# Attention with top-32: the projections of a pair of heads dealt over six stages, all behind the value products

**Trace summary.** One profiled execution on the slowest core, in us unless ns is written; L12 is line 12 of the kernel. 1 busy time (PEld: TensorE's weight loads), 2 busy tenths in 40 slices (PEclk: granted clock), 3 DMA queues, 4 the chain that ended last, 5 costly groups with the idle time before them and its releaser, 6 DMA issues. The chain is left out here.

```text
span 2829.8 us, 69141 instructions
## 1 busy us (share of the span) xinstructions
PE 2601.6 (92%) x25812; PEld 1826.6 (65%) x25812; DVE 2108.9 (75%) x7733; ACT 2042.8 (72%) x3132; POOL 118.1 (4%) x268
## 2 busy tenths in 40 slices
PE   6999999999999999999999999999999997666865
PEld 3666666666666666666666666666666666444543
DVE  4877877777777778877777787777787776865555
ACT  4888888888888888888888888888888887223322
POOL 0000000000000000000000000000000000000000
PEclk9999999999999999999999999999999999678988
DMA  2000000020000000200000001100000001000000
GB/s 86 8 10 8 8 8 8 8 67 8 8 8 4 8 8 6 67 8 8 6 8 8 8 8 38 38 8 8 8 8 8 8 5 49 18 1 5 4 4 4
DMA packets 43883, 42.39 MB, mean 15 GB/s; under 512 B 24033, under 2 KB 38529, under 8 KB 43649
## 3 DMA queue, kind: packets, MB, share of 16 engines
q1 hardware_dynamic: 43648, 40.18, 4.8%
HBM read 39.12 MB, written 1.05 MB: 14 GB/s over the span
## 5 line engine op out<-in xcount | busy, mean ns | idle before, releaser
L366 DVE MAX8 cand<-scores 128x8 f32<-128x128 f32 x4096 | 832.4, 277 | 146.5 <-issue 145.2
L410 DVE SCALAR_TENSOR_TENSOR probs<-scores,top,probs 128x1024 f32<-128x1024 f32 x512 | 654.9, 1307 | 283.4 <-POOLq L313 283.4
L481 ACT ACTIVATE scores<-ring 128x1024 f32<-128x1024 f32 x512 | 525.6, 1028 | 111.3 <-PE ring L642 108.5
L505 ACT ACTIVATE probs<-scores,neg_max 128x1024 f32<-128x1024 f32 x512 | 590.9, 1160 | 0.5 <-DVE neg_max L386 0.5
L642 PE MATMUL ring<-keys,q_x 64*128 64x512 f32 x2048 | 565.7, 630 | 7.7 <-issue 5.8
L481 ACT ACTIVATE pt<-ring 128x1024 f32<-128x1024 f32 x512 | 529.2, 1035 | 1.1 <-PE ring L657 1.1
L657 PEld LDWEIGHTS ring<-ident,probs 64*128 64x128 f32 x8192 | 324.3, 139 | 316.4 <-issue 316.2
L665 PE MATMUL o_acc<-pt,values 128*64 128x128 f32 x8192 | 503.5, 276 | 0.0
L611 PEld LDWEIGHTS ring<-wv_x,ctx_sb 128*128 128x128 f32 x4096 | 469.5, 192 | 43.8 <-issue 30.4
L611 PE MATMUL ring<-wv_x,ctx_sb 128*128 128x128 f32 x4096 | 488.0, 278 | 8.2 <-ACT pt L481 8.0
L603 PE MATMUL ring<-ctx_sb,wk_x 128*128 128x512 f32 x1024 | 474.6, 606 | 19.2 <-ACT pt L481 12.1
(11 more groups left out here) (178 smaller groups left out, 1560.7 us busy)
## 6 DMA issues: line engine op xcount, KB each, us to landing
ctx_sb<-ctx_t SPq DMA_DIRECT2D x16, 1024.0 KB, 5.2
wq_x<-w_pack SPq DMA_DIRECT2D x32, 128.0 KB, 2.3
wk_x<-w_pack SPq DMA_DIRECT2D x32, 128.0 KB, 2.2
wv_x<-w_pack SPq DMA_DIRECT2D x32, 128.0 KB, 2.2
wo_x<-w_out SPq DMA_DIRECT2D x32, 128.0 KB, 2.0
x_sb<-x SPq DMA_DIRECT2D x1, 1024.0 KB, 5.8
out<-x_out SPq DMA_DIRECT2D x8, 128.0 KB, 1.7
gate_in<-w_gate SPq DMA_DIRECT2D x1, 768.0 KB, 6.1
```

Of the source, the lines that this page charges most:

```text
L366: last = dve.max(cand[:, h, head, 8 * k:8 * k + 8], scores[:, h, head, k * GRP:(k + 1) * GRP])
L410: dve.scalar_tensor_tensor(out=probs[:, head, chunk], in0=scores[:, par, head, chunk], scalar=top[:, par, head, TOPK - 1:TOPK], in1=probs[ ...
L481: return act.activation(dst, src, ACT.Copy)
L505: act.activation(probs[:, head, chunk], scores[:, par, head, chunk], ACT.Exp, bias=neg_max[:, par, head:head + 1], scale=float(D) ** -0.5, ...
```

**Timings so far.**

| what | value |
|---|---|
| median of 3 runs | 2835.16 us |
| profiled execution, its own time | 2831.68 us |
| its span | 2829.8 us |
| PE busy | 2601.6 us, 92% |
| DVE busy | 2108.9 us, 75% |
| ACT busy | 2042.8 us, 72% |
| stretch 1000 to 1073: PE busy, DVE, ACT | 71.31, 57.00, 59.25 us of 73, granted clock 1.00 |
| the same for 2400 to 2830 (behind the cross attention) | 290.82, 263.14, 118.83 us of 430, granted clock 0.79 |
| one turn of the pair loop (a first score of h = 1 starts at 1000.74, the next at 1074.41) | 73.67 us |

**Reference program.**

```python
# B=4 batches, T=256 queries, S=4096 keys, DM=256, H=16 heads of D=64, all float32
def cross(x, ctx, mask, Wq, Wk, Wv, Wo, inv_temp):      # x is layer-normed
    q, k, v = heads(x @ Wq) * inv_temp, heads(ctx @ Wk), heads(ctx @ Wv)
    scores = where(mask, q @ k.T / 8, -inf)              # per head: 256 x 4096
    full = softmax(scores)
    threshold = top_k(scores, 32)[0][..., -1:]
    sparse = full * (scores >= threshold)
    sparse = sparse / (sum(sparse) + 1e-8)
    return (sparse @ v) @ Wo                             # summed over the heads
x = x + cross(...); x = x + self_attention(...); x = x + ffn(...)
```

**Change tried.** The dealing of K, V and X over the stages becomes one table, EXTRA; all of them stand behind the value products of their stage. In h = 0, V3 and K2 are in stage 0, X and K3 in stage 1, and stages 2 and 3 have none; in h = 1, each stage has what it had. EXPS gives a number of exponentials ahead of each extra and one behind the last. On DVE the window's own keeps become 0 and 1 (ahead of chunk 4), 2 (chunk 5), 3 (chunk 6), and four are left to the window after: 4 and 5 behind `largest`, 6 and 7 ahead of chunk 2. The explicit wait of the scores on the copies of K2 and K3 stays only for the first pair.

```diff
--- before.py
+++ after.py
@@ -33,7 +33,7 @@
 RUN = 512
 RUNS = B * S // RUN
 SLOW = 2048
-EARLY = 5
+EARLY = 4
 MASKED = -1.0e30
 LOWEST = -3.0e38
 EPS = 1e-5
@@ -49,28 +49,23 @@
 
 
 
-FORE = {(0, 0): (("V", 0, 3),), (0, 1): (("K", 0, 2), ("X", 0, 0)), (0, 2): (("K", 0, 3),),
-        (1, 2): (("K", 1, 0),), (1, 3): (("K", 1, 1), ("V", 1, 2))}
-AFT = {(1, 0): (("V", 1, 0),), (1, 1): (("X", 1, 0), ("V", 1, 1))}
-
-
-def fore_at(h, stage):
-
-
-    return FORE.get((h, stage), ())
-
-
-def aft_at(h, stage):
-
-    return AFT.get((h, stage), ())
-
-
-
-
-
-EXPS = (((1, 1), (1, 2), (1, 1), (1, 0)), ((2, 0), (2, 0), (1, 1), (1, 1)))
-
-KEEPS = {4: (0,), 5: (1,), 6: (2, 3, 4)}
+EXTRA = {(0, 0): (("V", 0, 3), ("K", 0, 2)), (0, 1): (("X", 0, 0), ("K", 0, 3)),
+         (1, 0): (("V", 1, 0),), (1, 1): (("X", 1, 0), ("V", 1, 1)), (1, 2): (("K", 1, 0),),
+         (1, 3): (("V", 1, 2), ("K", 1, 1))}
+
+
+def extras_at(h, stage):
+
+
+    return EXTRA.get((h, stage), ())
+
+
+
+
+
+EXPS = (((2, 2, 0), (1, 1, 0), (1,), (1,)), ((2, 0), (1, 1, 0), (2, 0), (2, 0, 0)))
+
+KEEPS = {4: (0, 1), 5: (2,), 6: (3,)}
 
 
 def use_there(g, use):
@@ -93,7 +88,7 @@
         for stage in range(STEPS // 2):
             for s in (2 * stage, 2 * stage + 1):
                 uses += [("S", h, s), ("T", h, s)]
-            uses += fore_at(h, stage) + aft_at(h, stage)
+            uses += extras_at(h, stage)
     return uses
 
 
@@ -449,10 +444,11 @@
             if unit_there(g, h, 1):
                 largest(1 - h)
             if unit_there(g, h, 2):
-                keep(w - 2, h, EARLY)
+                for e in (EARLY, EARLY + 1):
+                    keep(w - 2, h, e)
             for c in range(STEPS):
                 if c == 2 and unit_there(g, h, 2):
-                    for e in range(EARLY + 1, 8):
+                    for e in range(EARLY + 2, 8):
                         keep(w - 2, h, e)
                     inverse(w - 2, h)
                 if unit_there(g, h, 1):
@@ -542,28 +538,24 @@
                         act.wait_ge(ring_full, at(g, use) + 1)
                         copy(pt[:, c % 4, :].rearrange("p (n a q) -> p a n q", a=2, q=D),
                              ring[slot_of(g, use)][:].rearrange("p (a n q) -> p a n q", a=2, q=D)).then_inc(ring_free, 1)
-                fore, aft = EXPS[h][stage]
-                done = sum(n + k for n, k in EXPS[h][:stage])
-                if unit_there(g, h, 1):
-                    for e in range(done, done + fore):
-                        exponentials(w - 1, 1 - h, e)
-                for use in fore_at(h, stage) + aft_at(h, stage):
-                    if not there(g, use):
+                done = sum(sum(n) for n in EXPS[h][:stage])
+                for i, use in enumerate(extras_at(h, stage) + (None,)):
+                    if unit_there(g, h, 1):
+                        for e in range(done, done + EXPS[h][stage][i]):
+                            exponentials(w - 1, 1 - h, e)
+                    done += EXPS[h][stage][i]
+                    if not use or not there(g, use):
                         continue
                     kind, _, n = use
                     if kind == "X":
                         mixed(g, h)
+                        continue
+                    act.wait_ge(ring_full, at(g, use) + 1)
+                    src = ring[slot_of(g, use)][:]
+                    if kind == "K":
+                        copy(keys[:, n * WIDE_CH:(n + 1) * WIDE_CH], src).then_inc(ring_free, 1)
                     else:
-                        act.wait_ge(ring_full, at(g, use) + 1)
-                        src = ring[slot_of(g, use)][:]
-                        if kind == "K":
-                            copy(keys[:, n * WIDE_CH:(n + 1) * WIDE_CH], src).then_inc(ring_free, 1)
-                        else:
-                            copy(values[:, n * 8:(n + 1) * 8, :].rearrange("p a d -> p (a d)"), src)\
-                                .then_inc(ring_free, 1)
-                if unit_there(g, h, 1):
-                    for e in range(done + fore, done + fore + aft):
-                        exponentials(w - 1, 1 - h, e)
+                        copy(values[:, n * 8:(n + 1) * 8, :].rearrange("p a d -> p (a d)"), src).then_inc(ring_free, 1)
 
         for g in range(2):
             for h in range(2):
@@ -718,7 +710,7 @@
                     use = ("S", h, s)
                     if there(g, use):
                         begin(g, use)
-                        if h == 0 and s in (4, 6):
+                        if isinstance(g, int) and g == 0 and h == 0 and s in (4, 6):
                             pe.wait_ge(ring_free, at(g, ("K", 0, s // 2)) + 1)
                         score(g, h, s, slot_of(g, use), with_mask).then_inc(ring_full, 1)
                     use = ("T", h, s)
@@ -728,13 +720,11 @@
                         pe.wait_ge(masked, 8 * (w + back) + 2 * (c // 2) + 2)
                         pe.sem_inc(turn_begun, 1)
                         turn(c, slot_of(g, use)).then_inc(ring_full, 1)
-                for use in fore_at(h, stage):
-                    further(g, h, use)
                 if unit_there(g, h, 2):
                     for c in (2 * stage, 2 * stage + 1):
                         pe.wait_ge(ring_free, turned_use(g, h, c) + 1)
                         multiply(h, c).then_inc(pv_done, 1)
-                for use in aft_at(h, stage):
+                for use in extras_at(h, stage):
                     further(g, h, use)
 
         def all_pairs(with_mask):
```

**Effect.** Change in run time: -1.5%.

| | before | after |
|---|---|---|
| median | 2833.84 us (4 runs) | 2787.83 us (4 runs, 2785.00 to 2802.73) |
| profiled execution, its span | 2829.8 us | 2786.2 us |
| PE, DVE, ACT busy | 92%, 75%, 72% | 93%, 75%, 74% |
| ratio, 95% interval | | 0.9847 [0.9809, 0.9885] |

The kernel is 46 us faster by the medians; the ratio puts it at 1.5%.

What follows compares the result with a forecast made beforehand. PE was taken to bound the pair loop, waiting only for ACT. Saving 2.2 us less 0.5 us gives 1.7 us a turn, times some 31 turns 53 us, so 2782 us; predicted 2784 us, between 2758 and 2820.

Steps and rivals of the forecast that it cites:

- waits saved: Pair loop: PE's waits for copies by ACT go, 1.45 us a turn on record, up to 2.2 us in all.
- a new wait: PE's h = 1 window: a turn waits for DVE's masked chunk, about 0.3 to 0.6 us a turn, 0.5 in the sum.
- the limit in the loop: Pair loop: PE sets the time, busy 71.31 of 73 us at full granted clock, waiting only for ACT.
- short gaps beside the recorded waits: PE at each K and V: some 0.1 to 0.2 us each, also to go, making up to 2.2 us a turn.
- value products ahead of each K and V: Each stage with K or V: about 1.9 us of PE work during which ACT makes the copy, removing the wait.
- K3 behind X: h = 0: 3.7 us of PE work after X keeps its exponentials from delaying a copy; one turn had waited 0.78 us.
- The search: DVE in PE's h = 1 window: was to start 1.9 us into it instead of 0.9.
- end 1.5 us later in its window: X in h = 0 on PE: was to finish about 1.5 us later, with settle on DVE following by 3.8 us.
- a second keep of 1.2 us: DVE behind the search: 1.2 us more work, which with 1.0 us of later start uses up 2.0 us of slack.

**Why the prediction was right, and where its terms were off.**

The main cause of the 46 us: PE sets the length of a turn of the pair loop, and the change removes every recorded wait of PE for a copy by ACT, by the new dealing with its exponentials and the placement behind the value products together. Before it those waits took 29.5 us between 500 and 2000 us of the trace; after it, none. A turn went from 73.67 to 72.09 us, and some 31 turns of 1.58 us make 49 us, of which the median shows 46.

The forecast was 2.2 us of waits saved less 0.5 us of a new wait, 1.7 us a turn; measured were 2.38 less 0.80, 1.58 us a turn. The mechanism held. That the sum came so close is partly luck: the saving was put 0.18 us too low and the new wait 0.3 us too low, and the two errors work against each other.

**What bounds the kernel.** The prediction read PE as the limit in the loop, busy for 71.31 of 73 us at granted clock 1.00 and waiting only for ACT. That held. With X of h = 0 (X is the mixed step that makes the queries, the output projection and a flag) moved to the front of stage 0 on top of the change, a turn takes 71.29 us with PE busy for 71.29 us, and the kernel 2760.35 us: in the loop nothing but PE is left to shorten there.

**The waits that go.** The forecast was up to 2.2 us a turn, 1.45 us on record and the rest in short gaps beside the recorded waits. A gap is taken here from the start of the operation before to the operation's own start, less what that is where nothing disturbs it (0.62 us from a turn to what follows, 0.91 us from scores to a turn). The gaps ahead of V3 and K2, the one behind X, and those ahead of K3, K0 and K1 are then 0.35 + 0.30 + 0.95 + 0.20 + 0.26 + 0.18 = 2.24 us in one turn of before. Two of them with their recorded part, in the trace of before:

```profile
1042.93 0.69 PE L657 MATMUL ring<-ident,probs 64*128 64x64 f32 x16
1043.90 3.84 PE L611 MATMUL ring<-wv_x,ctx_sb 128*128 128x128 f32 x32 [0.28 <-ACT pt L481]
...
1051.93 0.69 PE L657 MATMUL ring<-ident,probs 64*128 64x64 f32 x16
1052.85 3.69 PE L603 MATMUL ring<-ctx_sb,wk_x 128*128 128x512 f32 x8 [0.23 <-ACT pt L481]
```

The kernel with all of them gone and no new wait (the one with X at the front) has a turn that is 73.67 - 71.29 = 2.38 us shorter, so the larger figure was the right one. The 0.14 us beyond the gaps fit K and V back to back: such a pair takes 7.20 us to the start of what follows (1014.22 to 1021.42 in the kernel after), where V and K take 3.77 and 3.63 us apart (1058.17 to 1061.94, 1005.70 to 1009.33), and the change has two such pairs a turn where before had one (K1 and V2, 1031.46 to 1038.66). That is 0.20 us, of which 0.06 us is lost around the turn behind V1.

**Why it takes the parts together.** The prediction gave the two reasons, value products ahead of each K and V and K3 behind X, but did not say what each is worth alone. The dealing over the stages, with the exponentials that fit it (and the new keeps), carries most of the gain: some 41 of the 46 us are there without the placement. The placement by itself loses. With every K, V and X behind the value products but the stages and exponentials as before, the kernel took 2999.09 us (1.059 times before): exponentials behind the last copy push back the next copy of scores, 0.78 us of wait in three stages of a turn, scores directly behind K3 wait 1.11 us for the copy of the keys that they read, and those behind X wait for X's copies. With the exponentials ahead of the last copy as well, the ratio was 1.0004 [0.9981, 1.0027]; only the waits behind K3 and X were left, 1.1 us each a turn, and they ate the gain. The new dealing moves K3 a stage ahead of its reader and puts 3.7 us of K3 between X and the next scores. With the dealing and the exponentials of the change but the projections ahead of the value products where they had been, it was 2792.02 us, 4 us more than with the whole change, which is within the intervals of the two ratios (0.9857 and 0.9847). There the small waits for a turned chunk were back, 0.97 us a turn, but X of h = 0 ended 17.2 us into its window (1022.52 to 1039.67) instead of 18.5 (1021.42 to 1039.95), and of the delay for DVE's keep 0.09 us was left instead of 0.81. So the placement takes some 1.0 us a turn away and brings 0.7 us of the new wait: a turn of 72.09 us against 72.33.

ACT's own times bear this out: a copy of 128x1024 took 1.02 us, and one followed another every 0.90 to 0.92 us, so a stage's four copies and one exponential fill the 4.9 us of a stage in which PE has no projection (1049.57 to 1054.46 in the kernel after, without a pause of ACT). By the Trainium skill (ScalarE: Activation LUTs, What ACT_TABLE_LOAD costs) an ACTIVATE with immediate scale and bias takes 186 ns and 0.833 ns an element and back-to-back ones overlap by about 93 ns; that gives an estimate of 1.04 us for such a copy and 0.95 us from one to the next, and the trace is 0.02 to 0.05 us below both.

**The wait that comes.** Forecast: 0.3 to 0.6 us a turn for a masked chunk in h = 1, because X of h = 0 ends later and DVE with it. The wait is there and in the right place, but larger: 0.64 us on record and 0.81 us of delay. The search was forecast 1.9 us into the window and started at 1.95. The mis-sized term lies behind that: from the start of the search to the keep behind it passed 5.84 us (1055.23 to 1061.07) where the same stretch of before has 5.46 (1001.60 to 1007.06), with a pause of 0.50 us inside it, and the turn began 0.16 us behind the end of the keep's last instruction. That pause stands in the h = 1 search of every turn from 500 to 2000 us of the kernel after; what makes it was not found.

One step on the way was mis-sized too. X of h = 0 was to end 1.5 us later in its window; it ended 1.07 us later (18.53 us in, against 17.46). The larger part is that PE itself got faster: its h = 0 window is 31.86 us long instead of 33.85, by the waits and gaps that went (1.80 us) and by K2 standing directly behind V3 (0.20 us). The first scores of that window and the end of X in the kernel after, then the first scores of the windows h = 0 and h = 1 before:

```profile
1021.42 1.13 PE L634 MATMUL ring<-keys,q_x 64*128 64x512 f32 x4
...
1039.25 0.70 PE L684 MATMUL ring<-wo_x,oT 64*128 64x256 f32 x4
```

```profile
1040.56 1.13 PE L642 MATMUL ring<-keys,q_x 64*128 64x512 f32 x4
...
1074.41 1.13 PE L642 MATMUL ring<-keys,q_x 64*128 64x512 f32 x4
```

So the keep behind `settle`, which follows X by 3.8 us in both, starts 9.53 us ahead of the h = 1 window instead of 12.59, 3.06 us less. From it to the end of the keep that PE needs DVE takes 19.80 us, and took 20.19 before (1061.82 to 1082.01, a turn of 73.67 us behind 1008.34), so that end comes 2.67 us later in the window, against 2.01 us of slack: 0.66 us, and with the 0.16 us above the delay that was measured.

**A cause named beside it that isn't one.** The prediction added a second keep of 1.2 us behind the search to the late start. As a sum that is sound, since the start at 1.9 us already has one keep less ahead of the search; as a cause of its own it is not. With the keeps dealt as before, only one stands there, and the kernel took 2793.29 us with a wait of 0.76 us where the change has 0.64: the search starts 1.7 us later instead. Both kernels run the same work between `settle` and the keep that PE needs, in 19.8 and 19.7 us with 0.4 and 0.5 us of pause. What moves its end is its beginning, and that follows X: with X at the front of stage 0 the wait was gone, and the time fell by 27 us to 2760.35, against 25 expected from 31 times 0.8.

**What remains open.** 31 turns times 1.58 us are 3 us more than the medians show, and 5 us more than the two traces do up to the end of the cross attention (2392.0 against 2348.0 us). Of these 2.9 us are in two pauses of PE at its ends: one near the end is 4.09 us in the trace after and 2.58 us before, another, for the first flags, 3.21 us and 1.78 us. The second comes with the new dealing over the stages: it is 3.2 us as well with the keeps dealt as before and with the projections ahead of the value products, and 1.78 us with the old dealing though placement and exponentials were changed. The first was 3.18 us with the projections ahead and under 1 us with X at the front of stage 0; what sets it is not shown.

**What to carry to other kernels.**

Where one engine fills a small ring and another empties it in order, read the ring as a schedule of both: ask for every use which copy it waits for, what the emptying engine has ahead of that copy, and what the next use reads. The Trainium skill (Perfetto Trace Analysis, Optimizing Tensor Performance, Matmuls) has independent matmul groups rotate through PSUM banks so that emptying one overlaps the next. All kernels here rotate over the same three slots, and how the same uses were ordered and dealt moved the time between 2760 and 2999 us.

Do not judge one part of a schedule by itself: the placement alone cost 166 us here, while beside the new dealing and its exponentials it took away 0.97 us of waits a turn, by estimate 30 us over 31 turns. Most of that shows only where X comes early too (2760.35 us); no run has the early X without the placement. And when a wait for a third engine appears, follow that engine back to its last idle moment: what starts it there sets the time of all that follows, and reordering its work in between did not help here.

**What the runs showed of the hardware.**

A turned chunk whose DVE instruction ended at 1063.55 was taken by PE at 1063.71, and a copy by ACT began 0.04 us after PE's modelled end of a projection (1043.62 behind 1039.88 + 3.70). K took 0.10 us less behind V than behind value products (3.53 against 3.63 us from its start to the next operation). Small as they are, such terms of 0.1 to 0.2 us, five or six a turn, decided between 1.45 and 2.38 us of gain.
